# An attention and expert block: the first of six positions of exponentials takes two groups of heads instead of three, the fifth takes three instead of two

**Profile.** The page is one execution under the profiler, slowest core; times in us unless marked ns, Lnnn a source line. Parts: engine busy times, 40 slices in busy tenths (PEclk is TensorE's granted clock), DMA queues, the critical chain, the costliest instruction groups (busy, mean ns, idle before and its releaser), DMA issues.

```text
span 2334.5 us, 34270 instructions
## 1 busy us (share of the span) xinstructions
PE 2011.0 (86%) x10096; PEld 1124.8 (48%) x10112; DVE 1607.1 (69%) x3215; ACT 1352.5 (58%) x2417; POOL 1085.1 (46%) x964
## 2 busy tenths in 40 slices
PE   5586888899999989999999999899999999897980
PEld 3122333445554555545455555555454555455660
DVE  5545576757778686868787787868786886646542
ACT  0464656577676666666767667566667666541110
POOL 1010204420254646372836466373737375837576
PEclk8597979799999999999999999999999999998995
DMA  2748324344263727263645537272636455435554
GB/s 93 159 112 250 73 44 109 88 118 107 86 202 97 184 76 204 92 171 95 172 156 140 144 102 218 85 180 70 178 118 168 111 136 174 118 102 161 177 167 95
DMA packets 229406, 311.23 MB, mean 133 GB/s; under 512 B 28513, under 2 KB 205025, under 8 KB 222321
## 3 DMA queue, kind: packets, MB, share of 16 engines
q1 hardware_dynamic: 143728, 183.18, 29.6%
q0 software_dynamic: 33280, 75.53, 12.2%
q10 hardware_dynamic: 52224, 50.34, 6.6%
HBM read 169.95 MB, written 138.48 MB: 132 GB/s over the span
## 4 chain that ended last, share of the span: by engine, by line
PE 62%; DVE 15%; ACT 6%; issue 5%; DMA 5%; SPq 4%; POOL 2%; ACTq 0%; POOLq 0%; DVEq 0%
PE GU L983 15%; PE S L1142 10%; PE S L1130 9%; PE Y L1039 7%; PE S L1106 6%; ACT pt L828 3%; DMA hin<-hs 3%; PE T L1006 3%; DVE mx L1371 3%; DVE pt L1386 3%; PE S L983 2%; SPq L479 2%; PE I L1022 2%; PE S L1197 2%; PE S L951 1%
## 5 line engine op out<-in xcount | busy, mean ns | idle before, releaser
L841 ACT ACTIVATE pt<-S 128x512 f32<-128x512 f32 x1024 | 548.0, 602 | 87.0 <-PE S L1130 75.6
L828 ACT ACTIVATE pt<-S 128x1024 bf16<-128x1024 f32 x384 | 385.4, 1029 | 93.5 <-PE S L1106 82.9
L1106 PE MATMUL S<-ks,qs 96*128 96x512 bf16 x1024 | 319.7, 414 | 97.1 <-ACT pt L828 44.9
L1130 PE MATMUL S<-qs,ks 98*128 98x512 bf16 x1024 | 323.3, 390 | 39.4 <-ACT pt L841 24.8
L983 PE MATMUL GU<-w_s,hT 128*128 x1376 | 332.9, 385 | 11.9 <-ACT hT L795 7.9
L652 POOL DMA_INDIRECT hs<-rows,idx x256 | 256.0, 1000 | 143.6 <-issue 74.5
L1386 DVE TENSOR_TENSOR pt<-pt 128x2048 bf16<-128x2048 bf16 (+3 forms) x384 | 305.4, 795 | 9.3
L983 PEld LDWEIGHTS GU<-w_s,hT 128*128 128x128 f32 x1376 | 258.5, 193 | 57.2 <-issue 22.5
L1142 PE MATMUL S<-pt,v_s 128*32 128x512 f32 x2048 | 282.1, 622 | 0.0
L627 POOL TENSOR_TENSOR rstd<-ve,mhalf 128x4 f32<-128x4 f32 x32 | 33.4, 1043 | 527.6 <-DVE ve L1443 527.4
L1039 PE MATMUL Y<-w_s,inT 128*128 (+1 forms) x1024 | 266.3, 388 | 9.2 <-ACT inT L802 6.0
(11 more groups left out here) (190 smaller groups left out, 3201.0 us busy)
## 6 DMA issues: line engine op xcount, KB each, us to landing
hin<-hs SPq DMA_DIRECT2D x192, 256.0 KB
ys<-yst ACTq DMA_DIRECT2D x192, 256.0 KB
part_rows<-parts SPq DMA_DIRECT2D x64, 384.0 KB, 2.6
qs<-part_rows SPq DMA_DIRECT2D x192, 128.0 KB
ks<-part_rows SPq DMA_DIRECT2D x192, 128.0 KB
hs<-yst SPq DMA_DIRECT2D x8, 1536.0 KB, 13.4
xl<-x SPq DMA_DIRECT2D x16, 512.0 KB, 5.6
xa<-x SPq DMA_DIRECT2D x16, 512.0 KB, 3.9
```

The costliest lines, as they stand in the source:

```text
L828: act.activation(tiles_b[e % 2][:, 2 * j:2 * j + 2, :], S4[:, lo:lo + 2, :], ACT.Copy).then_inc(s_ra, 1)
L841: act.activation(pt[:, g % 2, j, :], S[s % 3], ACT.Exp, scale=SM_SCALE).then_inc(s_ex, 1)
L1106: mm = pe.matmul(banks[j], qs[0:ROWS, h, q * P:(q + 1) * P], ks[0:ROWS, h, :], start=True, stop=True)
L1130: pe.matmul(S[s % 3], ks[0:ROWS + SHIFT_ROWS, h, kt * P:(kt + 1) * P], qs[0:ROWS + SHIFT_ROWS, h, :], start=True, stop=True).then_inc(s_st, 1)
```

**Timings so far.**

| what | value |
|---|---|
| time, median of three | 2324.27 us (2320.48 to 2339.28) |
| profiled execution | 2336.45 us, span 2334.5 us |
| PE busy | 2011.0 us, 86% of the span |
| DVE busy | 1607.1 us, 69% |
| ACT busy | 1352.5 us, 58% |
| POOL busy | 1085.1 us, 46% |
| PE's share of the chain that ended last | 62% |
| PE waiting for exponentials (ACT, L841) before scores (L1130) | 24.8 us in 60 waits |
| PE waiting for DVE before the transposes of the inner activations (L1022) | 25.4 us in 15 waits |
| granted TensorE clock, mean | 0.939 |

**Reference program.**

```python
h = _layernorm(x, axis=-1) * (1 + ca) + sa
x = x + ga * _L0_attn_ref(h, qkv_w, qkv_b, proj_w, proj_b)
h = _layernorm(x, axis=-1) * (1 + cb) + sb
x = x + gb * _L0_ffn_ref(h, gate_kernel, gate_bias, w_gate, w_up, w_down, sw_gate, sw_up, sw_down)

# attention, 16 heads of 16 channels, q and k turned by rope
attn = jnp.einsum('bhnd,bhmd->bhnm', q, k) * scale
attn = jax.nn.softmax(attn, axis=-1)
out = jnp.einsum('bhnm,bhmd->bhnd', attn, v)

# feed-forward: top 4 of 16 experts, chosen inside the two best of four groups
inter = jax.nn.silu(g) * u
y_e = jnp.einsum('enm,emh->enh', inter, w_down)
y = jnp.einsum('ne,enh->nh', combine, y_e)
```

**Change tried.** Position 8 runs groups 0 and 1 and leaves group 2 to position 9; groups 5, 8 and 11 move on by one position in the same way, and position 12 has groups 11, 12 and 13, position 13 groups 14 and 15 as before. The order of the groups, the number of instructions and what each computes stay. The normalisations follow their groups: the first (after group 3) is still at position 9, but group 4, which holds the last products that it needs, is the third group of position 9 now and was the second; the second one moves from position 10 to 11, the third stays at 12, behind the copy of the expert results.

```diff
-EXP_GROUPS = {8: 3, 9: 3, 10: 3, 11: 3, 12: 2, 13: 2}
+EXP_GROUPS = {8: 2, 9: 3, 10: 3, 11: 3, 12: 3, 13: 2}
```

**Outcome.** Slower: a run takes 2.1% more time than it did.

The changed kernel takes 2375.03 us (median of six runs, 2364.84 to 2389.86), the kernel before 2328.31 us (six runs, 2320.48 to 2343.95): a ratio of 1.0211, 95% interval 1.0173 to 1.0249. It is slower by 2.1%, some 47 us.

The account below looks back on a forecast made before the run. PE was taken to set the pace from position 9 to 13. Five even iterations at 3.5 to 4.7 us (18 to 23 us) plus 1 to 2 us from odd ones gave 2324 + 21 = 2345; predicted 2344 us, range 2325 to 2357.

Parts of the forecast that it names:

- the late normalisation with the router behind it: Position 9, even iterations: first normalisation starts some 2 us later, the router follows, so position 10's expert activation is late.
- ACT's wait for GpSimd: Even iterations from 6: GpSimd weighs expert rows first; ACT, already waiting 0.41 us for its subtraction, copies no earlier.
- the price of an even iteration: Position 12's net 1.96 us plus PE's wait at position 10: together 3.5 to 4.7 us in each of five iterations.
- position 12 gets 1.96 us longer: Position 12, all 16 iterations: one more group costs PE 1.96 us.
- what position 8 gives up is lost in position 9 of the five even iterations: Positions 8 and 9: ACT still waits for GpSimd, so position 8's saving is lost and position 12's 1.96 us are net cost.
- PE will wait some 2 us at position 10: Position 10, even iterations: expert activation comes some 2 us later behind normalisation and router, with no slack left for PE.
- 0 to 0.4 us in each odd iteration: Odd iterations: GpSimd's subtractions end over 3 us before ACT comes, so the earlier arrival does no harm; 0 to 0.4 us each.
- way to the other side: Copies hold ACT less, VectorE's router meets fewer GpSimd operations, PE keeps position 8's gain: 2323 us; no separate chance given.

**Why the prediction was right about the way and too small in size.**

The prediction forecast a slightly slower kernel, 2344 us within 2325 to 2357: some 20 us of loss, with a chance of 0.38 for over 1%. It named the late normalisation with the router behind it, and ACT's wait for GpSimd, and both are what the runs show. It came out at 2375 us, 47 us or 2.1% slower (ratio 1.0211, 1.0173 to 1.0249), outside the range.

**The main cause.** A group less at position 8 puts the last products of the first normalisation into the last group of position 9. The normalisation starts later (7.7 us into the position where it was 5.3, in the iterations that GpSimd does not disturb), the second half of the router stands behind it on VectorE, and the expert activation of position 10, for which PE waits, stands behind the router. With only the router's second half moved behind that activation the changed kernel took 2341.6 us, 1.0049 times the kernel before: 1.6 of the 2.1 points are gone. The second cause is GpSimd: in the even iterations ACT and VectorE meet it in the middle of its work. With only GpSimd's weighing put behind its subtractions the changed kernel took 2352.9 us, 1.0101 times before, which is 1.1 points, while the same move in the kernel before is worth nothing (0.9996, 0.9963 to 1.0029). With both moves the changed kernel is at 0.9944 (0.9909 to 0.9979). The two parts add to more than the loss. With both moves position 9 of the even iterations is 9.6 us shorter in the profile than in the kernel before, so waits are gone that this kernel had too.

**What failed: the price of an even iteration.** The prediction read its waits in iteration 8 and took 3.5 to 4.7 us for each of the five even iterations, 18 to 23 us. In the profiles iteration 8 lost 3.2 us over positions 8 to 12, near the forecast, and the others 9.0, 10.3, 6.7 and 9.5 us, 38.7 us together. Iteration 8 is the only even one in which the router's first half was done before GpSimd's subtractions began, and the only one in which VectorE got clearly faster from the start of the first normalisation to the activation (6.9 us, before 9.6). The next paragraphs take the terms one by one.

**The step "position 12 gets 1.96 us longer" was right.** It was +9.9 us in five iterations. It isn't the loss by itself: with a group moved from position 11 to 12 alone, the kernel stayed at 1.0006 (0.997 to 1.0042), because position 11 gave back what position 12 took.

**The step "what position 8 gives up is lost in position 9 of the five even iterations" was right in kind and too small.** It was sized as an even exchange. In the profiles position 8 gave 13.4 us and position 9 took 22.3 us, 8.9 us net. Of these, 3.0 and 4.0 us are from iterations 10 and 14, the two in which a long lockout of VectorE is new; the other three lost 0.3, 1.1 and 0.5 us. That lockout was missed. A router operation on 16 elements a partition takes 0.17 us alone; it took 3.5 us where GpSimd made a pause for ACT's copy between its two pairs of subtractions, and 5.74 us where it made none. With ACT early there is no pause any more: four of five even iterations had the long lockout, two of five before. The prediction took GpSimd's times as fixed and did not ask what its pause had been letting through. The Trainium skill, "SBUF — State Buffer", section "Who interferes with whom", says that a VectorE instruction with two SBUF inputs contends with a GpSimd instruction that reads SBUF, and that the pair of ports which the two engines share is an exclusive lock. The trace agrees that VectorE is held, and not for one instruction only: its operation, which has two inputs in SBUF, ended behind the last of four GpSimd instructions in a row that took 5.0 us together (1382.18 to 1387.19).

**The step "PE will wait some 2 us at position 10" of the even iterations was right in kind and half of the size.** It was 19.9 us in five, 4.0 us each on average (6.7, 0.1, 5.5, 4.2 and 3.3 us). Of the 5.5 us of iteration 10 the wait for the activation is 3.25 us, and a second part was in no term of the sum: in the seven microseconds behind the wait the granted clock is 0.51, about 1.2 GHz, so that eight matmuls took 3.03 us and not 1.89, and a group's products 1.94 us and not 1.06. Where the router was moved, neither the wait nor the slow matmuls are there (1.89 us again).

**The step "0 to 0.4 us in each odd iteration" missed.** Over positions 8 to 12 each of four lost 1.6 us: position 8 gave 7.6 us, position 12 took 8.9 us and position 10 5.2 us. ACT indeed found GpSimd's subtraction ready, as forecast, and the first normalisation was some 2 us later in its position, as forecast for the even ones. But in iteration 9 it also took 7.99 us from its start to the activation's (1258.79 to 1266.78), where 7.18 us passed before (1254.02 to 1261.20). The router met other operations of GpSimd: its last operation took 1.17 us beside one of them, 0.22 us before. The slack did not cover both, and PE waited 0.96 us.

**The forecast's way to the other side did not come about:** it had ACT held up for less and the router meeting fewer of GpSimd's operations. ACT was held for 3.42 us in iteration 8. The router did meet fewer of them in that iteration (6.9 us from the normalisation to the activation, before 9.6), but not in the others: in iteration 6 the same stretch took 10.3 us, before 7.7.

**What stays open.** The two profiled executions differ by 28.4 us (39.7 us from iteration 4 on), the medians by 47 us. The profiled execution of the kernel before was 8 us above its median and that of the changed kernel 10 us below its own. Why the typical difference is larger is open: the long lockout of VectorE may occur more often, or not, in the executions that were not profiled, and no run shows how often.

**What to carry to other kernels.**

When a piece of work moves from one slot to the next, follow the piece that waits for its last result, and then what stands behind that one in its engine's fixed order: here position 12, which got a group more, took only the 2 us of that group, and the larger part of the loss was in an activation that stood two jobs behind the late products. An order in which a long side job (here the router) stands behind a wait has to be looked at again with each split: the same move of the router saved 1.6% with one split of the groups and cost 3.2% with the other. A wait of the bottleneck engine can cost more than its length: one of 3.25 us, with the slow clock behind it, went with 5.5 us at its position. And one iteration is a poor sample: the one that was read here was the mildest of five.

**What the runs showed of the hardware.**

- VectorE and GpSimd: an operation of 0.17 us took 5.74 us beside four GpSimd operations without a pause, and 3.53 us where a pause of 1.00 us came after the first two. In the two even iterations in which GpSimd's pause went with the change (10, with 1.00 us of pause before, and 14, with 0.35 us), positions 8 and 9 together lost 3.0 and 4.0 us.
- TensorE's granted clock: 1.00 over a stretch of 7.00 us in which PE was busy 4.23 us and which ended inside a wait of 3.25 us, then 0.51 over the next 7.00 us in which it was busy 6.53 us, then 1.00 again. The low clock comes behind the wait, on work that is on the path: eight matmuls took 3.03 us there and 1.89 us at the full clock.
